# Depthwise convolution on TensorE with the high and low halves of 32 channels stacked in 64 partitions: eight 64x32 tiles in place of sixteen 32x32 tiles

## The diff under test

A chunk now has 18 products of four matmuls, each with 64 rows and 32 columns. The 64 rows are two blocks of 32 partitions: one holds the high halves of 32 channels, the other the low halves of the same channels. With `ws` = 0 both meet the high half of the tap, with `ws` = 1 the high half of the image meets the low half of the tap, and the rows of the low image meet zeros. Two chunks are in work at once, three products apart, which gives work to eight 64x32 tiles. The turned versions go down from four to two.

The image buffer keeps its size. Its two planes are now two arrangements: plane 0 for the blocks 0 and 2, plane 1 for the blocks 1 and 3. ScalarE writes the high half to plane 0, VectorE the low half to one of three slots in the attention buffer (`low`), and copies plane 0 to plane 1; four DMAs then carry the low half from the slot to the neighbouring 32 partitions (`lay_low`). The matmuls of a piece wait for these DMAs. The diagonals are built for both arrangements. The pointwise weights of the second output tile are loaded at the start of an image, as both turned sets now fit in one buffer.

```diff
-PRODUCTS = 3 * TAPS
-LANES = 4
+PRODUCTS = 2 * TAPS
+LANES = 2
+SLOTS = 3
 
...
-    Q = P // LANES
+    Q = P // 4
     CHUNKS = T * NC
-    LOW_FROM = 2 * TAPS
 
     def start_of(c):
 
-        return (PRODUCTS * c + LANES - 1) // LANES
+        return PRODUCTS * (c // LANES) + 3 * (c % LANES)
 
     PACKS = start_of(CHUNKS - 1) + PRODUCTS
     CHUNK_BANK = (4, 5, 0, 1, 3, 2)
 
     EDGE = [0] + [j * ROWS + 1 for j in range(1, NR)] + [HH]
+
+    def piece_rows(j):
+
+        return EDGE[j] + int(j > 0), EDGE[j + 1] + 1 + int(j == NR - 1)
 
...
+        slot_rows = ROWS + 2
+        low = att16[:, 0:SLOTS * slot_rows * PW].rearrange("p (k h w) -> p k h w", k=SLOTS, w=PW)
...
-        diag = sb("diag", [P, 2, 2, TAPS, Q], F16)
+        diag = sb("diag", [P, 2, 2, 2, TAPS, Q], F16)
...
-                    for first, end, shift in ((0, P - m * Q, m * Q), (P - m * Q, P, m * Q - P)):
+                    for first, end, shift in ((0, P - m * H, m * H), (P - m * H, P, m * H - P)):
...
+            def lay_low(b, n):
+
+                t, j = n // NR, n % NR
+                first, end = piece_rows(j)
+                sp.wait_ge(img_ok, nth(img_ok, b, n + 1))
+                for r in range(4):
+                    to = r ^ 1
+                    sp.dma_start(stack[to * Q:(to + 1) * Q, r % 2, first:end, :],
+                                 low[r * Q:(r + 1) * Q, n % SLOTS, 0:end - first, :]).then_inc(laid[n % SLOTS], 16)
...
@@ -451,17 +475,28 @@
                 else:
                     sp.wait_ge(pw_ok, nth(pw_ok, b, 0))
                 load_w(b, 0)
-                for q in range(NQ):
+                load_w(b, 1)
+                for q in range(NR + 2):
                     load_again(b, q)
-                if not last:
-                    sp.wait_ge(x1_ok, nth(x1_ok, b, NQ))
-                    load_x(b + 1, 0)
+                lay_low(b, 0)
+                load_again(b, 6)
+                load_again(b, 7)
+                lay_low(b, 1)
+                lay_low(b, 2)
+                load_again(b, 8)
+                lay_low(b, 3)
+                for n in range(NQ - 3):
+                    if n + 9 < NQ:
+                        load_again(b, n + 9)
+                    if n == NQ - 5 and not last:
+                        sp.wait_ge(x1_ok, nth(x1_ok, b, NQ))
+                        load_x(b + 1, 0)
+                    if n > 0:
+                        lay_low(b, n + 3)
 
                 if not last:
                     sp.wait_ge(dwp_ok, nth(dwp_ok, b, CHUNKS))
                     load_x(b + 1, 1)
-                sp.wait_ge(hlo_ok, nth(hlo_ok, b, CHUNKS))
-                load_w(b, 1)
...
+            sp.wait_ge(taps_ok, 3)
+            for h in range(2):
+                for r in (h, h + 2):
+                    to = r ^ 1
+                    sp.dma_start(taps_hl[to * Q:(to + 1) * Q, h, 0],
+                                 taps_hl[r * Q:(r + 1) * Q, h, 0]).then_inc(taps_laid, 16)
...
-                    for i in range(2):
-                        ins = pool.tensor_tensor(diag[:, t % 2, i],
-                                                 quad[:].unsqueeze(1).to_broadcast([P, TAPS, Q]),
-                                                 taps_hl[:, i, t, :].unsqueeze(2).to_broadcast([P, TAPS, Q]),
-                                                 ALU.mult)
+                    for h in range(2):
+                        for i in range(2):
+                            ins = pool.tensor_tensor(diag[:, t % 2, h, i],
+                                                     quad[:].unsqueeze(1).to_broadcast([P, TAPS, Q]),
+                                                     taps_hl[:, h, i, t, :].unsqueeze(2).to_broadcast([P, TAPS, Q]),
+                                                     ALU.mult)
...
-                        pool.memset(flat16[:, :, 0:PW + 1], 0.0)
-                        pool.memset(flat16[:, :, (HH + 1) * PW + 1:(HH + 2) * PW], 0.0)
-                        pool.memset(seam16[:, :, 1:HH + 1, :], 0.0).then_inc(zero_ok, 1)
+                        pool.memset(flat16[:, 0, 0:PW + 1], 0.0)
+                        pool.memset(flat16[:, 0, (HH + 1) * PW + 1:(HH + 2) * PW], 0.0)
+                        pool.memset(seam16[:, 0, 1:HH + 1, :], 0.0).then_inc(zero_ok, 1)
...
-                edge = rim_hl[:, t, :]
+                edge = rim_hl[:, t, 0:1]
                 if j == 0:
-                    act.activation(flat16[:, :, 0:PW + 1], edge.unsqueeze(2).to_broadcast([P, 2, PW + 1]), ACT.Identity)
+                    act.activation(stack[:, 0, 0, :], edge.to_broadcast([P, PW]), ACT.Identity)
                 if j == NR - 1:
-                    act.activation(flat16[:, :, (HH + 1) * PW + 1:(HH + 2) * PW],
-                                   edge.unsqueeze(2).to_broadcast([P, 2, PW - 1]), ACT.Identity)
-                act.activation(seam16[:, :, top + 1:end + 1, :],
-                               edge.unsqueeze(2).unsqueeze(3).to_broadcast([P, 2, end - top, 2]),
+                    act.activation(stack[:, 0, HH + 1, :], edge.to_broadcast([P, PW]), ACT.Identity)
+                act.activation(stack[:, 0, top + 1:end + 1, 0:PW:PW - 1],
+                               edge.unsqueeze(2).to_broadcast([P, end - top, 2]),
                                ACT.Identity).then_inc(rim_ok, 1)
 
 
...
-                dve.scalar_tensor_tensor(img16[:, 1, top + 1:end + 1, 1:1 + WW],
+                first, last_row = piece_rows(j)
+                mine = low[:, n % SLOTS]
+                if n >= SLOTS:
+                    dve.wait_ge(laid[n % SLOTS], laid_after(b, n - SLOTS))
+                edge = rim_hl[:, t, 1:2]
+                rows = last_row - first
+
+                def border(where, shape):
+                    if t == 0:
+                        dve.memset(where, 0.0)
+                    elif len(shape) == 2:
+                        dve.tensor_copy(where, edge.to_broadcast(shape))
+                    else:
+                        dve.tensor_copy(where, edge.unsqueeze(2).to_broadcast(shape))
+
+                if j < SLOTS:
+                    border(mine[:, 0:rows, 0:PW:PW - 1], [P, rows, 2])
+                if j == 0:
+                    border(mine[:, 0, 1:1 + WW], [P, WW])
+                if j == NR - 1:
+                    border(mine[:, rows - 1, 1:1 + WW], [P, WW])
+                dve.scalar_tensor_tensor(mine[:, top + 1 - first:end + 1 - first, 1:1 + WW],
                                          feat[:, t, top * WW:end * WW].rearrange("p (h w) -> p h w", w=WW),
-                                         s_at[:, t:t + 1], img16[:, 0, top + 1:end + 1, 1:1 + WW],
-                                         ALU.mult, ALU.subtract).then_inc(img_ok, 1)
+                                         s_at[:, t:t + 1], stack[:, 0, top + 1:end + 1, 1:1 + WW],
+                                         ALU.mult, ALU.subtract)
+                if n == 0:
+                    dve.wait_ge(zero_ok, nth(zero_ok, b, 1))
+                if t > 0:
+                    dve.wait_ge(rim_ok, nth(rim_ok, b, n - NR + 1))
+                dve.tensor_copy(flat16[:, 1, first * PW:last_row * PW],
+                                flat16[:, 0, first * PW:last_row * PW]).then_inc(img_ok, 1)
...
                     if n + 5 < NQ:
                         add_x(b, n + 5)
+                    hidden_high(b, 2 * n)
+                    if 0 < n and n + 3 < NQ:
+                        image_low(b, n + 3)
                     if n < NR:
                         lines(b, 2 * n + 1)
-                    hidden_high(b, 2 * n)
                     hidden_high(b, 2 * n + 1)
                     if n % NR == NR - 1:
                         flags(b, n // NR)
-                    if 0 < n and n + 3 < NQ:
-                        image_low(b, n + 3)
...
-                    ins = mm(rot_ps[:, m, :], twice[:, m * Q:m * Q + P], rot_in[:], start=True, stop=True)
+                    ins = mm(rot_ps[:, m, :], twice[:, m * H:m * H + P], rot_in[:], start=True, stop=True)
...
                 if c == 0:
                     pe.wait_ge(x1_ok, nth(x1_ok, b, 1))
-                    pe.wait_ge(zero_ok, nth(zero_ok, b, 1))
...
                 if c % 2 == 0:
-                    pe.wait_ge(ihi_ok, nth(ihi_ok, b, n + 1))
-                    if n >= NR:
-                        pe.wait_ge(rim_ok, nth(rim_ok, b, n - NR + 1))
+                    pe.wait_ge(laid[n % SLOTS], laid_after(b, n))
 
 
             def product(b, c, p):
+
 
 
                 t, j = c // NC, c % NC
                 if p == 0:
                     chunk_waits(b, c)
-                if p == LOW_FROM and c % 2 == 0:
-                    pe.wait_ge(img_ok, nth(img_ok, b, c // 2 + 1))
-                xs = int(p >= LOW_FROM)
-                k, ws = (p - LOW_FROM, 0) if xs else (p // 2, p % 2)
+                k, ws = p // 2, p % 2
                 dy, dx = k // 3, k % 3
-                for at in range(LANES):
-                    src, dst = (at + j) % LANES, at
```

(49 more changed lines are left out.)

## The computation

```python
# layer 0: attention against 64 bases, three rounds
x = x + _L0_conv_ref(_gn(x), bases)          # softmax(f^T b), b from f and attention, x3, then b attention^T

# layer 1
h = depthwise_conv_3x3(_gn(x), dw_w) + dw_b  # feature_group_count = 512
h = relu(_bn(h, ...));  h = where(amax(|h|) < 4.0, 0, h)      # per channel and image
h = conv_1x1(h, pw_w) + pw_b
h = relu(_bn(h, ...));  h = where(amax(|h|) < 0.001, 0, h)
x = x + h
```

## Baseline

| | |
|---|---|
| time, median of 3 | 749.11 us (747.78 to 749.81) |
| the profiled execution: its time, its span on the slowest core | 749.93 us, 748.2 us |
| spans of the eight cores | 736.3 to 748.2 us |
| granted TensorE clock, median of each die | 0.949, 0.949 |
| PE busy, matmuls | 578.9 us (77%), 11,625 |
| of these L1487, depthwise | 135.5 us, 6,912; idle before them 64.6 us, nearly all "issue" |
| DVE, ACT, POOL busy | 431.9 us (58%), 305.6 us (41%), 234.9 us (31%) |
| chain that ended last | PE 57%, DVE 18%, issue 15%, DMA 4%, ACT 3% |

### Profiler output for the unedited kernel

The page is one execution under the profiler, slowest core; times in us unless marked ns, Lnnn a source line. Parts: engine busy times, 40 slices in busy tenths (PEclk is TensorE's granted clock), DMA queues, the critical chain, the costliest instruction groups (busy, mean ns, idle before and its releaser), DMA issues.

```text
span 748.2 us, 25351 instructions; the slowest of 8 cores (736.3 to 748.2 us)
## 1 busy us (share of the span) xinstructions
PE 578.9 (77%) x11625; PEld 350.5 (47%) x11625; DVE 431.9 (58%) x768; ACT 305.6 (41%) x457; POOL 234.9 (31%) x175
## 2 busy tenths in 40 slices
PE   0335979999966756879978979999966675869994
PEld 0314946574634434334334863765543444424441
DVE  4789583464665635485667874635746466233433
ACT  0467351223253343257445752212334443245553
POOL 1433021221145444156240412202124554344400
PEclk9977999999999999999987999999999999989998
DMA  8702100013422030431625220003422100105432
GB/s 245 268 0 61 55 1 3 1 27 130 132 87 72 21 116 4 170 96 73 232 89 186 87 86 1 4 2 114 141 61 89 60 5 5 59 1 170 168 113 112
DMA packets 26012, 62.61 MB, mean 84 GB/s; under 512 B 7818, under 2 KB 7858, under 8 KB 24754
## 3 DMA queue, kind: packets, MB, share of 16 engines
q1 hardware_dynamic: 25328, 60.85, 24.7%
q10 hardware_dynamic: 578, 0.15, 0.1%
HBM read 43.16 MB, written 17.83 MB: 82 GB/s over the span
## 4 chain that ended last, share of the span: by engine, by line
PE 57%; DVE 18%; issue 15%; DMA 4%; ACT 3%; POOL 2%; SPq 1%; DVEq 0%; ACTq 0%; POOLq 0%
PE banks L1532 17%; PE banks L1487 17%; PE banks L1326 8%; PE banks L1359 4%; DVE feat L1082 2%; PE banks L1427 2%; PE banks L1366 2%; PE banks L1342 2%; DVE bn_s L841 2%; DMA pad<-x 2%; DVE small L864 2%; PE banks L1430 1%; POOL work L538 1%; DMA y<-feat 1%; DVE feat L878 1%
## 5 line engine op out<-in xcount | busy, mean ns | idle before, releaser
L1487 PE MATMUL banks<-pad,diag 32*32 32x512 f16 x6912 | 135.5, 391 | 64.6 <-issue 64.5
L1487 PEld LDWEIGHTS banks<-pad,diag 32*32 32x32 f16 x6912 | 91.6, 89 | 103.5 <-issue 87.7
L569 POOL TENSOR_TENSOR pix<-work,pix 128x512 f16<-128x512 f32 x64 | 91.3, 1433 | 124.5 <-DVE pix L1047 124.5
L685 ACT ACTIVATE work<-banks,rot 128x512 f32<-128x512 f32 x64 | 49.7, 777 | 139.5 <-PE banks L1487 92.9
L1532 PE MATMUL banks<-pix,work 128*128 128x512 f16 x384 | 92.3, 402 | 4.3 <-POOL work L538 4.3
L1532 PE MATMUL banks<-pix,w 128*128 128x512 f16 x384 | 86.9, 387 | 7.5 <-DVE w L1070 7.5
L698 ACT ACTIVATE att<-banks,c,i 128x512 f32<-128x512 f32 x64 | 49.3, 776 | 92.9 <-PE banks L1532 82.2
L1047 DVE TENSOR_SCALAR_CACHE_REDUCE pix<-work 128x512 f16<-128x512 f32 x64 | 43.6, 682 | 68.9 <-ACT work L685 68.8
L547 POOL TENSOR_TENSOR att<-work,att 128x512 f16<-128x512 f32 x24 | 27.8, 1158 | 117.5 <-ACT att L738 117.5
L1532 PEld LDWEIGHTS banks<-pix,work 128*128 128x128 f16 x384 | 39.0, 103 | 52.8 <-issue 13.7
L1532 PEld LDWEIGHTS banks<-pix,w 128*128 128x128 f16 x384 | 38.0, 100 | 54.0 <-issue 11.8
(11 more groups left out here) (217 smaller groups left out, 923.4 us busy)
## 6 DMA issues: line engine op xcount, KB each, us to landing
stage<-x SPq DMA_DIRECT2D x32, 512.0 KB, 3.9
y<-feat SPq DMA_DIRECT2D x64, 256.0 KB, 3.3
pad<-x SPq DMA_DIRECT2D x3, 2048.0 KB, 10.8
stage<-x SPq DMA_DIRECT2D x2, 2048.0 KB, 9.5
stage<-x SPq DMA_DIRECT2D x2, 1024.0 KB, 9.4
att<-x SPq DMA_DIRECT2D x1, 2048.0 KB, 21.5
feat<-x SPq DMA_DIRECT2D x1, 2048.0 KB, 21.5
w<-pw_split SPq DMA_DIRECT2D x8, 192.0 KB, 3.2
```

Of the source, the lines that this page charges most:

```text
L569: pool.tensor_tensor(hid[:, j, t, 1, :], work[:, c % 4, :], hid[:, j, t, 0, :], ALU.subtract).then_inc(hlo_ok, 1)
L685: act.activation(work[:, c % 4, :], banks[:, CHUNK_BANK[c % 6], :], ACT.Relu, bias=rot[:, j % LANES, T + t:T + t + 1], scale=rot[:, j % LA ...
L1487: ins = mm(banks[dst * Q:(dst + 1) * Q, CHUNK_BANK[c % 6], :].rearrange("p (h w) -> p h w", w=WW), diag[src * Q:(src + 1) * Q, t % 2, ws, ...
```

## Timing with the edit

The kernel now needs 3.0% less time.

The changed kernel takes 726.01 us (median of 4 runs, 724.15 to 727.21) against 748.44 us of the kernel before in the same runs: ratio 0.9702, 95% interval 0.9667 to 0.9738, so 22 us faster. It lies outside the predicted range of 672 to 722 us: the direction is right, the gain is two fifths of the 58 us that were forecast.

A forecast was written before the change was run, and what follows sets the result against it. Instruction supply bounds TensorE's depthwise stage, the array nearly as tightly after the change: 75 us of matmuls and reconstructions plus 7 us of start and waits make 82 instead of 111.1 us, twice per core; 749 - 58 = 691 us, range 672 to 722.

The forecast's parts named there:

- 14 us on this way: Image piece's new path to TensorE: 4 us at stage start plus 3 us of waits inside, for each of two stages.
- 75 us for the matmuls and reconstructions: Each depthwise stage after the change: 65 us of matmuls plus twelve reconstructions of nearly 1 us, about 75 us.
- 4 us on the start of the stage and 3 us on waits inside: Depthwise stage: allowance for the new path through ScalarE, VectorE, copy and four transfers before TensorE may read a piece.
- The supply of instructions: Depthwise TensorE before the change: instruction supply sets 3.83 us periods; 27 become 18, so 69 us instead of 103 us.
- The array: Depthwise TensorE after: eight tiles at once, 226 ns per 512 columns, 65 us of matmuls; nearly as tight as instruction supply.
- rival in which such tiles run only four at a time: Depthwise stage needs 130 us plus reconstructions, kernel near 800 us; strongest way to slower, all slower outcomes given 0.09.
- VectorE's work: Depthwise stage: 61.2 us of VectorE work grows by sixteen copies of 0.4 to 1.3 us to 67 to 82 us.
- milder rival: Depthwise stage: VectorE and the transfer chain set the pace, half the gain is lost, near 720 us; no separate chance given.
- halved masking: Pointwise weights: masking halved by the change may add a few us, left out of the forecast.

## Afterwards

### Why the prediction was wrong

**The main cause.** The change had been forecast to gain 58 us (29 us for each of two images) and gained 22 us, from 748.4 to 726.0 us. What took most from the gain is the way that a piece of the image now goes before TensorE may read it. VectorE writes the low half and copies a plane, SyncE issues four transfers, and the last has to land. With the same matmuls but the image made as before (no copy, no transfers, no border work in the slots) the kernel took 0.9344 of the time before instead of 0.9702, 27 us less, and the two depthwise stages took 87.0 and 83.1 us instead of 103.2 and 94.1 us. The prediction had put 14 us on this way. The rest of the miss is its 75 us for the matmuls and reconstructions of a stage: even with the old way of the image, the two stages took 20 us more than twice that.

**The step that failed: "4 us on the start of the stage and 3 us on waits inside".** The start was sized well enough: from the first reconstruction to the first full run of depthwise matmuls there are 13.2 us instead of 11.1 us. The waits inside were the mis-sized term: with and without copy and transfers the stages differ by 16.2 and 11.0 us, against 3 us each, 21 us too little in sum. (The 75 us for the matmuls and reconstructions were 20 us too little in sum, as told below.) Of the 27 us, 17.7 us are idle time of TensorE (28 us instead of 10 us in both stages; 22 us of it end with a transfer), and 9.5 us are longer busy time. About 5 us of the latter are twelve pieces that a wait for transfers breaks in two (4.5 us instead of 4.1 us each). Behind the longest wait, 277 matmuls took 10.9 us instead of 7.9 us and began at a granted clock of 0.50 (1.2 GHz). But without copy and transfers slow stretches cost stage 1 about as much (4.8 us), so a lower clock doesn't explain the difference; why it fell was not tested.

In one piece of stage 1, TensorE went on 6.6 us after VectorE's copy: 2.5 us up to the last of four issues and 4.0 us to its landing. Ahead of that stand a low half of 1.3 us and a copy of up to 1.4 us in VectorE's fixed order, which the other work of a piece has delayed already. The image has one buffer, and rows for the next channel tile may only be written once the chunks that read the old rows are done; that this leaves too little time for so long a way is read from the program. No run gave the image a second buffer, spread the issues over another queue or put VectorE's operations back in their old order. The prediction listed these links and never added them up against the time between two channel tiles.

**Transfers or VectorE?** Both, in one chain. Leaving out only the transfers brought the ratio from 0.9702 to 0.9457 (18 us), leaving out only the copy to 0.9513 (14 us). Leaving out two of four transfers brought the two stages from 197.3 us (194.5 us in a second measurement) to 186.6 us, where none gave 179.3 us; their number or their bytes count, not only the latency of one.

**The supply of instructions: right.** The prediction took the "issue" gaps for a lack of instructions, which fewer matmuls would remove. Before, TensorE ran 128 small matmuls in 2.13 us and then stood 1.71 us in "issue". Depthwise idle time that ended in "issue" was 64.5 us; after the change all idle time before these matmuls is 26.8 us, of which 22.0 us end with the new transfers. The instruction queue carried 91 packets of 16 KB before and 73 after, 18 fewer for 4,608 fewer matmuls and weight loads, so 256 instructions a packet. Nothing was run that changes the number of instructions alone. The Trainium skill, page "Runtime: NRT & Kernel Launch", section "Instruction fetch mechanics", says that instructions come in blocks of 16 KiB, 256 instructions, and that fetching them is mostly hidden. The blocks agree with this trace (256 instructions a packet, and 128 matmuls and 128 weight loads a period). That fetching is hidden does not hold for the kernel before, if the gaps are its refills: 1.71 of 3.83 us stood open, and the measurement decides.

**The array: right in its rate, too small as a sum.** Forecast were eight 64x32 tiles at once and 65 us of matmuls, 75 us with the reconstructions. Measured are 144 matmuls in 4.13 us, so 2304 x 28.7 ns = 66 us, and 4.92 us for a piece with its reconstruction where nothing else waits. The rival in which such tiles run only four at a time is refuted by the same number. But with the old way of the image the stages still took 87.0 and 83.1 us. In stage 1 of that run TensorE stood 3.6 us for the sum with x and 2.8 us in "issue", and 4.8 us went to three stretches at a mean granted clock of 0.64 to 0.81. With 66 us of matmuls and about 9 us of reconstructions that makes 86 us. The stage before could have warned: its 27 periods of 3.83 us are 103 us, and it took 111.1 us, so 8 us lay outside such a sum already, and the forecast for the stage after dropped them.

**VectorE's work: right in size, wrong in use.** 67 to 82 us were forecast for a stage and 76 to 77 us measured, 15 us more than before. It was compared with the length of the stage, where it fits, and not with its place in the chain.

**The milder rival came true.** The prediction named "VectorE and the transfer chain set the pace", with about 720 us, as the second way to miss. The kernel took 726 us, and by these runs it should have been the main case. The 720 us were half of the gain and not a sum of its own.

**Outside the stage.** A few microseconds for the halved masking and the earlier weight load had been left out: 4.8 us came back behind the stage of image 2, most of it in TensorE's wait for the masked weights (6.2 to 2.5 us), and 5.1 us were lost ahead of stage 1. The two nearly cancel. Of the 5.1 us, 3.0 us lie ahead of the first reconstruction, where executions of the same code differed by as much (180.7 to 183.9 us).

**Image 1 gained 8 us, image 2 14 us.** The 2 MB load of the next image was issued ahead of the last two pieces' transfers, one of which then took 8.9 us to land instead of 2.4 us, and TensorE stood 5.7 us. Issued behind them, with landings of 3.3 us at most, the load let stage 1 shrink from 103.2 to 96.3 us, but the whole kernel stayed at a ratio of 0.9693: the stretch up to the next image's stage grew by 5.1 us.

### What to carry to other kernels

When a change swaps matmuls for data movement, write the new way of one buffer piece as a sum: every engine in its order, each issue of the queue, the landing. Set that sum against the time from "the old content is free" to "the new content is read", not against the busy share of the engines. Set the sum for the old stage against its measured time first, and carry what it misses (here 8 us) over to the new one. And where "issue" gaps in a stream of small matmuls come at a fixed number of instructions, fewer instructions can remove most of them: a third fewer matmuls took them from 32.7 us to 2.4 us in the first stage.

### What the runs showed of the hardware

A plain copy on VectorE waits for GpSimd. VectorE, and below it GpSimd, in the timeline of the kernel after:

```profile
222.00 0.42 DVE L1092 COPY pad<-pad 128x1056 f16<-128x1056 f16 x1
...
251.24 1.40 DVE L1092 COPY pad<-pad 128x1056 f16<-128x1056 f16 x1
...
257.39 1.38 DVE L1092 COPY pad<-pad 128x1056 f16<-128x1056 f16 x1
```

```profile
250.11 2.23 POOL L612 TENSOR_TENSOR pix<-work,pix 128x512 f16<-128x512 f32 x1 [1.23 <-DVE pix L1116]
253.31 1.17 POOL L612 TENSOR_TENSOR pix<-work,pix 128x512 f16<-128x512 f32 x1 [0.98 <-DVE pix L1116]
256.31 2.17 POOL L612 TENSOR_TENSOR pix<-work,pix 128x512 f16<-128x512 f32 x1 [1.83 <-DVE pix L1116]
```

The copy at 222.00 us meets no GpSimd instruction and takes 0.42 us. Those at 251.24 and 257.39 us end at 252.64 and 258.77 us, 0.3 us after GpSimd's subtraction ends (252.34 and 258.48 us), and show 1.4 us. GpSimd's subtraction in turn shows 2.2 instead of 1.17 us where VectorE's low half (two inputs) had begun just before it: at 250.04 us, beside the subtraction's 250.11 us. Over ten copies of stage 1 the mean was 1.0 us. By the Trainium skill, page "SBUF — State Buffer", section "SBUF: two separate sides", the two engines share a pair of ports that one of them holds for a whole instruction while the other stands; the trace agrees with this.

Small transfers cost their issue. SyncE's queue was held 0.5 to 1.9 us (median 0.59 us) for each of the 128 transfers of 66 or 74 KB, with a median of 2.4 us to landing. The Trainium skill, page "DMA: Bandwidth & Descriptors", section "Issuing engines are not separate DMA queues", calls the time to start a DMA usually small beside the DMA itself. Here it is 2.5 us from the first of four issues to the fourth, as long as the median landing of one.

The longest "issue" gaps stand beside a large load. In stage 1 of the kernel before, the gaps that end at 289.27, 293.10 and 296.83 us are 1.5 to 1.7 us long. The gap that ends at 272.57 us is 3.42 us long, with the DMA engines 87% busy by a load of 2 MB, and the next one 3.12 us, at the end of that load (13%). With the changed kernel's load moved behind the last transfers, a gap of 2.8 us stood beside it (75%). It would fit that the supply of instructions stands behind the load; no run tested it.
